# Four-layer graph network on one core: pairing of node tiles for the sums of transposed x, a bank for the row sums, the order of the load queue, and the queue of the sums' stores

### Which function is being tuned?

```python
x = layernorm(x + L0(x))   # x1 = x @ W1 + b1; four gated aggregations over the edges; concat [x1, out]
x = layernorm(x + L1(x))   # relu(x @ Ws0 + mean(x) @ Wn0 + b0), then h @ Ws1 + mean(h) @ Wn1 + b1
x = layernorm(x + L2(x))   # h = x @ W; e = exp(-leaky(al[src] + ar[dst])); sum of e * h[dst] over
                           # the edges of src, divided by (the row sum of e + 1e-5); elu
x = layernorm(x + L3(x))   # relu(segment_sum((x @ W)[src] * norm) + b)
```

### Which lines change?

- The halves are other tiles: `TOP` and `BOTTOM` pair (2, 3), (4, 5), (6, 7), (0, 8) and (1, 9), where before tile t was paired with t + 5. The first three pairs lie in the two `XT` buffers together, and their sums are made from these without a load; only the last two pairs of each layer load a tile again, into buffers `XS` of their own, so that 8 loads are left of 20.
- The row sums have bank 1, the turned attention columns bank 5 while an aggregation runs, and the aggregation jobs go round 4 banks instead of 6.
- SyncE's list has the loads of units first, then weights, rows, tiles and x, and then the stores; the sums are stored from ScalarE's queue. Some early loads and casts of a stage are moved, and the places of the sums in the list (`S_JOB`) with them; in a stage's first five weight jobs VectorE makes the sums ahead of the job's eviction.
- The tiles with low parts go round in plain order, and some buffers lie elsewhere.

The core of the diff (left out: renamed indices in stores and loads of tiles, the layout of buffers, and a few waits that follow from it):

```diff
+TOP, BOTTOM = (2, 4, 0, 1, 6), (3, 5, 8, 9, 7)
+SUMMED = (0, 1, 4, 2, 3)
...
-    UNIT_LOAD.setdefault(max(_j - 5, _late - 2), []).append(_u)
+    UNIT_LOAD.setdefault(LAST_GATE + (-2, -1, -1, 0, 2)[_u] if _u < NH else max(_j - 5, _late - 2), []).append(_u)
...
-        _gate = JOBS[_before].kind == "gate"
         for _k in range(4):
-            SLAB_AT.setdefault(_before - 2 + _gate, []).append(4 * _P + _k)
+            SLAB_AT.setdefault(_before - 2 + (JOBS[_before].kind == "gate" and _k > 1), []).append(4 * _P + _k)
         for _i in range(2):
-            PAIR_LOAD.setdefault(_before - 4 + _gate, []).append(2 * _P + _i)
+            PAIR_LOAD.setdefault(_before - 4, []).append(2 * _P + _i)
...
-    XPOS[0, _d] = J0[3] + _d + 3 if _d < 8 else LAST_GATE + 2 * _d - 14
+    XPOS[0, _d] = J0[3] + _d + 3 if _d < 7 else LAST_GATE + 2 * _d - 13
...
-S_JOB = [48, 49, 51, 53, 55,
-         AJ[0][6][0], AJ[0][7][0], AJ[0][8][0], SJ[2][0][1], SJ[2][1][0],
-         AJ[1][7][1], AJ[1][8][1], AJ[1][9][1], SJ[4][0][1], SJ[4][1][0],
-         AJ[2][7][1], AJ[2][8][1], AJ[2][9][1], SJ[5][0][1], SJ[5][1][1]]
+S_JOB = [J0[3] + 6, J0[3] + 8, LAST_GATE + 2, LAST_GATE + 4, LAST_GATE + 6,
+         AJ[0][4][0], AJ[0][6][0], AJ[0][8][0], AJ[0][9][0], SJ[2][0][2],
+         AJ[1][5][1], AJ[1][7][1], AJ[1][9][1], SJ[4][0][0], SJ[4][0][4],
+         AJ[2][5][1], AJ[2][7][1], AJ[2][9][1], SJ[5][0][0], SJ[5][1][0]]
 NS = len(S_JOB)
-X1_AT, S_STORE = {}, {}
-S_X = [(0, 1, 0, 1, 0)[n] if n < 5 else 2 * (n % 5 == 1) for n in range(NS)]
-S_O = [S_X[n] if n < 5 else 0 for n in range(NS)]
+X1_AT, S_AT, S_STORE = {}, {}, {}
 for _n, _j in enumerate(S_JOB):
     S_AT.setdefault(_j, []).append(_n)
-    S_STORE.setdefault(_j + 1, []).append(_n)
-    _same = [i for i in range(_n) if S_X[i] == S_X[_n] and i // 5 == _n // 5]
-    X1_AT.setdefault(max(before(_j, 9.0), S_JOB[_same[-1]] + 2 if _same else 0), []).append(_n)
+    S_STORE.setdefault(_j + (JOBS[_j].kind != "gate"), []).append(_n)
+    if _n % NH >= 3:
+        X1_AT.setdefault(before(_j, 14.0) if _n >= NH else J0[3] + 3 + _n % NH, []).append(_n)
...
-LOW_TILE = (2, 1, 0, 2, 1, 0, 2, 1, 2, 0)
+LOW_TILE = [_d % 3 for _d in range(NT)]
...
-    return (5, 0, 1, 2, 3, 4)[YI[j] % 20 % 6]
+    return (2, 3, 4, 0)[YI[j] % 20 % 4]
...
+SUM_BANK = 1
...
-            add(first, j, Group("sum", 6 + job.d % 2, job.d))
+            add(first, j, Group("sum", SUM_BANK, job.d))
...
-                add(after, j, Group("att", 6 + d % 2, d))
+                add(after, j, Group("att", 5 if job.kind == "ag" else 6 + d % 2, d))
...
+                    row(4096, [f"XS{i}" for i in range(4)], [128, 2 * QW], f32),
...
-        X1 = [mx["X10"], mp["X11"], ms["X12"]]
-        SO = [mx["SO0"], mp["SO1"]]
+        XS = [mg[f"XS{i}"] for i in range(4)]
...
-        def sum_uses(which, b, n):
-            return sum(1 for i in range(n + 1) if which[i] == b)
+        def sums_at(n):
+
+            I, i = divmod(n, NH)
+            b = max(i - 2, 0)
+            if b == 0:
+                return I, SUMMED[i], b, mx["X10"], mx["SO0"]
+            return I, SUMMED[i], b, XS[b - 1 + 2 * (I > 0)], XS[b - 1 + 2 * (I == 0)]
+
+        def stored(q, which, n):
+
+            I, i = divmod(n, NH)
+            q.wait_ge(which[max(i - 2, 0)], 16 * (I + 1 if i > 2 else 3 * I + i + 1))
 
         def stored_sums(q, n):
 
-            q.wait_ge(d_so[S_O[n]], 16 * sum_uses(S_O, S_O[n], n))
-            q.wait_ge(d_sx[S_X[n]], 16 * sum_uses(S_X, S_X[n], n))
+            stored(q, d_so, n)
+            stored(q, d_sx, n)
...
+                last = JOBS[UJ[35 * w] - 1]
                 if u >= 3:
                     q.wait_ge(s_ul, u - 2)
-                else:
+                if i == 2 and last.kind == "gate":
                     product(q, LAST_GATE - 1)
-                if i < 3 and JOBS[UJ[35 * w] - 1].kind == "ag":
-                    product(q, AJ[JOBS[UJ[35 * w] - 1].a][NT - 2][0])
+                elif i == 2 and last.kind == "ag":
+                    product(q, AJ[last.a][NT - 2][0])
                 if p in (0, 1, 6):
-                    d = t if p < 6 else NH + t
+                    d = TOP[t] if p < 6 else BOTTOM[t]
...
-                I, t = divmod(n, NH)
-                if n == 0:
-                    q.wait_ge(d_ts, 16 * 4)
-                elif n == 1:
-                    q.wait_ge(s_tanh, e_done(LAST_GATE))
-                elif n == 15:
-                    q.wait_ge(d_ts, 16 * 24)
-                same = [i for i in range(n) if S_X[i] == S_X[n]]
-                if same:
-                    q.wait_ge(d_sx[S_X[n]], 16 * len(same))
-                if S_X[n] == 2:
-                    product(q, UJ[35 * (2 * I if I < 3 else 5) - 1])
-                row_stored(q, I, t)
-                sy.dma_start(X1[S_X[n]][:], xt_d[I][t]).then_inc(d_x1[S_X[n]], 16)
-
-            def store_s(n):
-                I, t = divmod(n, NH)
-                q.wait_ge(s_sum4, n + 1)
-                sy.dma_start(s_d[I][t][1], X1[S_X[n]][:]).then_inc(d_sx[S_X[n]], 16)
-                sy.dma_start(s_d[I][t][0], SO[S_O[n]][:]).then_inc(d_so[S_O[n]], 16)
+                I, t, b, wide, _o = sums_at(n)
+                if I == 1:
+                    q.wait_ge(s_tt, TE[X_GROUP[1, 5 + b]])
+                else:
+                    q.wait_ge(s_xo, NT * (I - 1) + 6 + b if I else 2 * b)
+                row_stored(q, I, TOP[t])
+                sy.dma_start(wide[:], xt_d[I][TOP[t]]).then_inc(d_x1[b], 16)
...
-                if j - 1 > LAST_GATE and j - 1 < NJ and JOBS[j - 1].w in SELF and JOBS[j - 1].kind == "sw":
-                    store_own(j - 1)
-                for n in S_STORE.get(j, []):
-                    store_s(n)
-                for m in SUM_STORE.get(j, []):
-                    store_sum(m)
+                for u in UNIT_LOAD.get(j, []):
+                    load_unit(u)
                 for i in PAIR_LOAD.get(j, []):
                     load_pair(i)
-                for u in UNIT_LOAD.get(j, []):
-                    load_unit(u)
                 if j + 2 < NJ and JOBS[j + 2].kind == "ag":
                     load_rows(j + 2)
                 for a, d in AR_LOAD.get(j, []):
                     load_tile(a, d)
                 for n in X1_AT.get(j, []):
                     load_x1(n)
+                if j - 1 > LAST_GATE and j - 1 < NJ and JOBS[j - 1].w in SELF and JOBS[j - 1].kind == "sw":
+                    store_own(j - 1)
+                for m in SUM_STORE.get(j, []):
+                    store_sum(m)
...
+                            if e >= 2:
+                                q.wait_ge(s_sum4, NH * I + SUMMED.index((TOP if e in TOP else BOTTOM).index(e)) + 1)
...
+            def store_s(n):
+                I, t, b, wide, other = sums_at(n)
+                q.wait_ge(s_sum4, n + 1)
+                ac.dma_start(s_d[I][t][1], wide[:]).then_inc(d_sx[b], 16)
+                ac.dma_start(s_d[I][t][0], other[:]).then_inc(d_so[b], 16)
...
-                    product(q, LAST_GATE if u == 2 else LAST_GATE - 2)
+                    product(q, LAST_GATE - 2 + u)
                 elif i < 3 and JOBS[UJ[35 * w] - 1].kind == "ag":
-                    a = JOBS[UJ[35 * w] - 1].a
-                    product(q, AJ[a][NT - 1 if i == 2 else NT - 3][0])
-                    if i == 1:
-                        q.wait_ge(d_sx[2], 16 * sum_uses(S_X, 2, NH * INPUT[w] + 1))
+                    product(q, AJ[JOBS[UJ[35 * w] - 1].a][NT - 3 + i][0])
...
                 for l, d in APPLY_AT.get(j, []):
                     apply(l, d)
+                for n in S_STORE.get(j, []):
+                    store_s(n)
...
-                chain("v", ve.tensor_scalar(RS[:, d:d + 1], bank[6 + d % 2][0:T, 0:1], 1e-5, None, ALU.add))
+                chain("v", ve.tensor_scalar(RS[:, d:d + 1], bank[SUM_BANK][0:T, 0:1], 1e-5, None, ALU.add))
...
+                I, t, b, w, o = sums_at(n)
+                a, x5 = (XT[(NT * I + rows_[t]) % 2][:].rearrange("p k n -> p (k n)") for rows_ in (TOP, BOTTOM))
+                q.wait_ge(s_te, TE[X_GROUP[I, BOTTOM[t]]])
+                if b:
+                    a = w
+                    q.wait_ge(d_x1[b], 16 * (I + 1))
+                    if I == 0:
+                        q.wait_ge(s_xo, 4 + 2 * b)
+                elif n % NH:
+                    stored_sums(q, n - 1)
+                elif I:
+                    stored_sums(q, n - 3)
+                if n in (0, 15):
+                    q.wait_ge(d_ts, 16 * (24 if n else 4))
                 chain("v", ve.tensor_tensor(o[:, QW:2 * QW], x5[:, 0:QW], x5[:, QW:2 * QW], ALU.add))
                 chain("v", ve.tensor_tensor(o[:, 0:QW], a[:, 0:QW], x5[:, 0:QW], ALU.subtract))
                 mine()
-                chain("v", ve.tensor_tensor(a[:, 0:QW], o[:, QW:2 * QW], a[:, 0:QW], ALU.subtract))
-                mine()
-                ve.tensor_tensor(a[:, QW:2 * QW], a[:, QW:2 * QW], a[:, 0:QW], ALU.subtract).then_inc(s_sum4, 1)
```

(93 more changed lines are left out.)

### What did one profiled run look like?

The page is one execution under the profiler, slowest core; times in us unless marked ns, Lnnn a source line. Parts: engine busy times, 40 slices in busy tenths (PEclk is TensorE's granted clock), DMA queues, the critical chain, the costliest instruction groups (busy, mean ns, idle before and its releaser), DMA issues.

```text
span 1535.0 us, 19642 instructions
## 1 busy us (share of the span) xinstructions
PE 1461.9 (95%) x6625; PEld 1164.4 (76%) x6625; DVE 1065.9 (69%) x1765; ACT 801.6 (52%) x1568; POOL 235.4 (15%) x329
## 2 busy tenths in 40 slices
PE   7999999999879999999999999999999999989997
PEld 6887877778667777888777778776777777767776
DVE  9888889987555676556556766778568666656555
ACT  7677776768535355433453553344565665455321
POOL 0110021334210000000100001652002443100011
PEclk9999999999989999999999999999999999999999
DMA  5334175336788978456889784688554753764353
GB/s 202 121 119 133 42 255 179 123 100 223 263 311 321 341 280 297 162 188 250 279 325 331 276 297 136 224 293 326 180 150 140 235 168 133 269 224 154 111 149 94
DMA packets 145490, 322.59 MB, mean 210 GB/s; under 512 B 26666, under 2 KB 53796, under 8 KB 142312
## 3 DMA queue, kind: packets, MB, share of 16 engines
q1 hardware_dynamic: 133854, 282.45, 54.4%
q10 hardware_dynamic: 11530, 38.77, 7.1%
HBM read 212.07 MB, written 109.10 MB: 209 GB/s over the span
## 4 chain that ended last, share of the span: by engine, by line
PE 60%; DVE 13%; DMA 11%; ACT 9%; issue 4%; SPq 2%; POOL 1%; ACTq 0%; DVEq 0%; POOLq 0%
PE bank L1287 11%; PE bank L1298 8%; PE bank L1270 7%; PE bank L1271 7%; PE bank L1272 7%; DMA us<-xt_d 4%; ACT Tt L1420 4%; PE bank L1291 3%; PE bank L1289 3%; DMA us<-s_d 3%; PE bank L1242 2%; PE bank L1239 2%; PE bank L1240 2%; DVE Tt L1834 2%; PE bank L1167 1%
## 5 line engine op out<-in xcount | busy, mean ns | idle before, releaser
L2126 DVE TENSOR_TENSOR ul<-us,uh 128x500 fp32r<-128x500 f32 x210 | 142.3, 679 | 182.3 <-ACT uh L1562 182.2
L1287 PE MATMUL bank<-Zh,Mh 125*125 125x512 f32 (+1 forms) x610 | 241.0, 396 | 0.0
L1562 ACT CAST uh<-us 128x500 fp32r<-128x500 f32 x210 | 127.7, 610 | 193.8 <-DMA us<-xt_d 88.2
L1270 PE MATMUL bank<-s0h,uh 128*125 128x512 f32 x440 | 177.2, 403 | 14.9 <-DVE ul L2126 7.8
L1270 PE MATMUL bank<-s1h,uh 128*125 128x512 f32 x400 | 162.4, 406 | 20.7 <-DVE R L1923 12.4
L1271 PE MATMUL bank<-s0l,uh 128*125 128x512 f32 x440 | 175.6, 399 | 0.0
L1272 PE MATMUL bank<-s0h,ul 128*125 128x512 f32 x440 | 175.0, 398 | 0.0
L1271 PE MATMUL bank<-s1l,uh 128*125 128x512 f32 x400 | 160.4, 401 | 0.0
L1272 PE MATMUL bank<-s1h,ul 128*125 128x512 f32 x400 | 159.9, 400 | 0.0
L1298 PE MATMUL bank<-Zl,Mh 125*125 125x512 f32 (+1 forms) x410 | 158.8, 389 | 0.0
L1287 PEld LDWEIGHTS bank<-Zh,Mh 125*125 125x125 f32 x610 | 114.2, 187 | 27.3
(11 more groups left out here) (220 smaller groups left out, 3189.1 us busy)
## 6 DMA issues: line engine op xcount, KB each, us to landing
us<-s_d SPq DMA_DIRECT2D x120, 250.0 KB, 5.1
t_d<-TB SPq DMA_DIRECT2D x24, 1024.0 KB, 4.9
WSA<-t_d SPq DMA_DIRECT2D x48, 512.0 KB, 5.5
us<-xt_d SPq DMA_DIRECT2D x90, 250.0 KB, 5.2
Ar<-a_d SPq DMA_DIRECT2D x70, 312.5 KB, 3.1
xt_d<-XT ACTq DMA_DIRECT2D x40, 500.0 KB, 4.3
x_d<-XO ACTq DMA_DIRECT2D x30, 512.0 KB, 3.8
R<-x_d SPq DMA_DIRECT2D x60, 256.0 KB, 4.3
```

The lines of the kernel that those rows point to most:

```text
L1270: te.matmul(o, a, SH[h][k][:], start=(new and k == 0), stop=False, skip_group_check=not new)
L1287: te.matmul(o, hi_[:, s, :], zh, start=(s == 0), stop=False)
L1562: ac.copy(uh[U_RING[u]][:], us[U_RING[u]][:]).then_inc(s_uh, 1)
L2126: ve.tensor_tensor(ul[U_RING[u]][:], us[U_RING[u]][:], uh[U_RING[u]][:].bitcast(f32), ALU.subtract).then_inc(s_ul, 1)
```

### How fast was the old version?

| | before |
|---|---|
| median of 3 runs | 1536.05 us (1534.73 to 1536.58) |
| profiled execution: time, span | 1536.79 us, 1535.0 us |
| TensorE busy | 1461.9 us (95%) |
| VectorE busy | 1065.9 us (69%) |
| ScalarE busy | 801.6 us (52%) |
| GpSimd busy | 235.4 us (15%) |
| DMA | 322.59 MB, mean 210 GB/s |
| us<-s_d, issue to landing | 120 issues of 250.0 KB, 5.1 us |
| us<-xt_d, issue to landing | 90 issues of 250.0 KB, 5.2 us |
| granted TensorE clock, mean | 0.985 |

### Did it help?

New time over old: 0.9659, so faster.

The changed kernel takes 1483.76 us (1478.99 to 1485.09), against 1535.39 us for the kernel before in the same set of runs: a ratio of 0.9659 (0.9635 to 0.9683), so it is 52 us, 3.4%, faster. The forecast was 1521 us.

The account below looks back on a forecast made before the run. TensorE was taken to bound the kernel, its waits for other engines being the time to win. The terms 9 + 7 + 2 - 3 = 15 us took 1536 to 1521 us, range 1511 to 1533.

Parts of the forecast that it names:

- The row sums: Third aggregation: matmuls wait 9.6 us for ScalarE's copies of transposed x in shared banks; a bank of their own gives 9 us.
- The start of the weight products: First 156 us of weight products: 7 us counted of a 16.8 us gap in TensorE's busy time, clock included.
- Reloads, order, early loads: Weight stages: twelve of twenty reloads dropped, eight loaded earlier, unit loads ahead of stores; no separate size for each.
- Later weight stages: Weight stages after the first: 2 us counted from fewer and earlier reloads and unit loads put ahead of stores.
- ScalarE's waits and stores: ScalarE now waits for each sum and issues two stores: charged as a loss of 3 us.
- The strongest way to a slower kernel: ScalarE, held at sums' stores, delays casts and copies; some ten sums cost TensorE 2.5 us each: 1552 us; slower: chance 0.10.
- 106 us of SyncE at the sums' stores: Weight stages: SyncE stands 106.0 us at stores of sums before it can load the next units.

### Why was the prediction right in its direction and wrong in its size?

The prediction said 15 us faster, from 1536 to 1521 us; the kernel got 52 us faster, 1483.8 us. The main cause: TensorE's waits were shortened in the two places that had been named, the row sums' bank (17.2 us less in its stage) and the start of the weight products (20.6 us less), and with the waits went time at the lower clock, which no row of waits shows. Over the whole kernel TensorE's idle time fell by 36.9 us (73.1 to 36.2) and its busy time, for the same 6625 matmuls, by 16.5 us (1461.9 to 1445.4). Within the span the records of the clock have 45.3 us at 1.2 GHz before and 24.8 us after, worth half the difference, 10.2 us. The last 6 us of busy time are settled in part: in the stage of the row sums eight waits cost some 2 us beyond gap and clock. It may be that the first matmuls after a gap start further apart; no run tried that.

- **The row sums were to give 9 us.** They shared a bank with the copies of transposed x, and waited 9.6 us in eight gaps. The mechanism was right, the size was not: the term took the row of the wait for its whole price. With the banks alone changed the kernel took 1517.9 us instead of 1537.2, 19.2 us less (14 to 23 by the interval), and the attention aggregation went from 168.5 to 152.2 us. Of these 16.3 us, 9.6 are idle time, 5.1 are half of the 10.2 us at the lower clock, and the other 1.6 us are busy time beyond both. With the row sums always in the bank that is emptied first, the waits fell by only 1.9 us and the kernel by 6.9 us: every gap was then 0.97 us instead of up to 1.45 us, and no spell at the lower clock followed. How much the clock adds is partly luck: with the old banks put back into the changed kernel the stage grew by 18 us, of which 14.5 us were idle time and only 1.7 us clock. The other 3 us of the banks' gain are spread over other stages, in which single executions differ by as much.
- **The start of the weight products was to give 7 us of the 16.8 us in which TensorE wasn't busy there, "clock included".** This is the step that failed most. In the whole first stage idle time went from 14.9 to 2.7 us, and 17.1 us at the lower clock went to none: the stage fell from 124.1 to 103.5 us, 20.6 us (12.2 of idle time and 8.5 of clock). To take less than half of the gap had no row behind it, and the clock, 0.93 over this stage, was to be charged beside the gap, not inside it.
- **Reloads, order, early loads.** The prediction named the right levers and gave no price to each. Reordering SyncE's list alone gave 10.4 us: ScalarE's waits for units fell from 174.3 to 69.9 us and TensorE's for their low parts from 11.6 to 3.6 us. Leaving out all twenty reloads alone gave 9.8 us, and 13.6 us on top of banks, order and ScalarE's stores. In the kernel before, VectorE waited at sums only twice, 5.6 us in all, but a wait of TensorE of 4.3 us hung on one of these and went with the reloads. Ten reloads put back into the changed kernel, late and for tiles just stored, cost about 34 us: VectorE stood 35.5 us at sums, and TensorE's wait for low parts, which come behind them in VectorE's list, went from 5.9 to 24.6 us.
- **Later weight stages were to give 2 us.** They gave 9.2 us: 1.8, 4.5, 0.5 and 2.4 us in the second, the third and fourth together, the fifth and the sixth. The second aggregation gave 3.5 us more and the time ahead of the first stage 2.7 us. The forecast looked at the sums only where they cost most, though they recur in every layer.
- **ScalarE's waits and stores were charged with 3 us.** The sign was wrong: moved alone, the stores made the kernel 3.6 us faster (1.7 to 4.9 by the interval).
- **The strongest way to a slower kernel,** ScalarE held at the sums so that the copies of x are late, had something in it, though not through the stores. In the changed kernel ScalarE's copies wait 17.7 us, in seven waits, for VectorE's sums (9.4 us in two before), because a pair keeps both buffers until its sum is made. With the old banks this reached TensorE, whose row sums waited 13.8 us instead of 9.6 us; with a bank of their own the row sums wait for no copy.
- **106 us of SyncE at the sums' stores** were named as what holds back the loads of units. Taken off SyncE's queue alone, that wait was worth 3.6 us, since SyncE then stood elsewhere and ScalarE's waits for units fell only to 134.2 us; and a kernel without reloads kept 105.3 us of it and was still 9.8 us faster. What told the price here was not SyncE's wait but how late the units came.

Of the 52 us, the runs that add parts one after the other give: banks 19.2; order and ScalarE's stores 28.9 - 19.2 = 9.7; no reloads 13.6; then 8 us for the new pairs, the places of their sums and what else the change holds, by elimination only; and some 3 us for the early unit loads (4 us when they were put back alone, inside the noise, with the slabs giving nothing). That is 53 us, as near as separate sets of runs allow. The 13.6 us are for all twenty reloads left out, with other values in the sums, where the change drops twelve; so the split between reloads and the 8 us is not exact.

### What carries over to other kernels?

Where TensorE is the bound, count its idle time, and then count beside it half of the time that the clock's records show at the lower level. Here the whole change gave 53 us of span for 36.9 us of idle time, and the row sums' stage changed by 1.3 to 1.7 times its idle time, by how many of its gaps had low clock behind them. A bank that two engines handed to each other in turn made a wait in eight of ten tiles here, and another bank took it away: 19 us, with two banks given up that weren't missed (1535.8 us with four in rotation). The page "PSUM — Partial Sum Buffer" of the Trainium skill, section "PSUM bank collisions raise a hardware error", says that two engines must not be in the same quadrant of a bank at once. No run here shows that. And on engines that run in order, look for the operand that comes from memory although it is on chip at another time: the sums without any reload were worth 9.8 us alone and 13.6 us with the queue already in order. What pairing the tiles that are resident together gives by itself was not tried.

### What did the runs show that was not expected?

- Of the gaps ahead of row sums, none of the 30 of 0.97 us, in seven executions, had time at 1.2 GHz behind it; of the 24 of 1.45 us 11 had, each 3.4 us of it. In the kernel before it was three of four, with the old banks in the changed kernel none of four. In the fifth weight stage nearly the same idle time, 5.3 us instead of 5.9 us, went with a stage shorter by 5.3 us, at a clock of 1.00 instead of 0.95. A gap alone doesn't settle it: one of 2.04 us had a spell behind it in one execution and none in another.
- Parts of a change to separate queues and banks nearly added up: 33.2 us singly, 28.9 us together.
- SyncE's waits for room for the next unit grew in the faster kernel: 342.1 us, against 144.5 us before.
